# Vision tower with experts: small transfers on another queue, longer pieces of w2, and low parts of w1's second part on GpSimd

## The chip, the cores and the metric

The kernel runs on one core of a Trainium2 chip. The time is the device time of one execution in microseconds (us); the figure for a kernel is the median of its runs. TensorE (PE) multiplies, VectorE (DVE) and ScalarE (ACT) work elementwise, GpSimd (POOL) does elementwise work and issues indirect and accumulating transfers, SyncE (SP) issues plain transfers.

## The reference

64 images of 64x64 become 1024 tokens of 192 values: five shifted copies are concatenated, cut into 16x16 patches, normalised and projected. Then come attention within an image, gated by group weights, and a mixture of 8 experts, of which each token takes two.

```python
h = tok(x)                              # shifted concat, patchify, layernorm, (3840 -> 192)
h = h + attn(layernorm(h))              # scores * group weights, softmax, proj
x = layernorm(h)
v = clip(x @ v_w + v_b, -3, 3)          # one value per token
feats = green_diag(v)                   # a recurrence over the 16 tokens of an image, both ways
comb = top-2 of softmax(x @ gate_w + gate_b), normalised
h1 = gelu(einsum('bnd,edf->bnef', x, w1) + b1)      # E=8, D=192, F=768
y = einsum('bnef,efd->bned', h1, w2) + b2
out = h + einsum('bne,bned->bnd', comb, y) + bk_scale * (clip(feats) @ out_w + out_b)
```

## The kernel before

One program per engine, ordered by hand with semaphores. Its stages follow each other: the tokenizer (until `t_sum`), attention (two halves f of 512 tokens, four tiles of 128 each), the second layer norm with the gate, the tables that sort tokens into blocks of one expert, and the loop over 20 blocks of 128 rows.

**Weights.** w1 has 192 rows per expert: `w1a` (rows 0 to 127) and `w1b` (rows 128 to 191). The product is made in a high and a low part of the weights. A load puts the exact weights into `w1al` or `w1bl` (for `w1bl` twice, on partitions 0 to 63 and 64 to 127); ScalarE writes the rounded, negated high part to `w1ah` or `w1bh` (`high_w1`, L566 and L569, semaphore `a_hi`); then the high part is added to the exact weights, which leaves the low part. Before the change that addition is an accumulating transfer which GpSimd issues for a pair of experts (`low_of_pair`, L384, `d_lo`). `w1bl`'s rows 64 and 65 get the bias (`d_bias`, L411). The memory of `w1bl`'s first two experts is lent to the tokenizer and attention; the other six experts' lies outside it. `w1bl` is loaded by SP at L310, after attention's last projection (`pe_vg` at 2).

**w2** (L322) is loaded by SP into the memory of attention's buffers, `attn`, in eight transfers, one per expert; row `c*128 + p` of an expert goes to partition p as chunk c, so that each piece is a row of 768 bytes.

**SP's order after attention:** `hn2_rows` (the normalised rows, written to memory for the gather) for each half, w2 of two experts, v2 (L330, the gate's value v turned around from 8x128 to 64x16, twice), w2 of six experts, the features z (L338), the output of the base (L343).

**The features.** The recurrence runs as `grow_chain` over 16 steps on `grow` and `slope`. GpSimd does steps 0 to 5, then `tabr`'s second half (L444), then steps 6 to 8 after VectorE's comparisons L1021 (`ON_POOL` is 9); VectorE does the rest after `comb`, and then `features`, which ends with z. z goes by transfer into `rows_last`, which `base(q)` (L1447, q 0 to 3, two tiles each) multiplies by the spectral weights and b2; `add_base` (L1124) adds it to the residual.

**The tables.** L975 compares expert numbers, `M` is their sum, TensorE ranks, VectorE makes slots; `v_blk` releases GpSimd's and ScalarE's halves of `tabr`; L1021 makes sixteen `ohoff`; TensorE's 16 table matmuls (L1374) need all three. From their result come the gather's indices `gid`, then the combination weights `cw` and `comb`, from which GpSimd makes `wtab` (L502, three products).

**The loop.** For a block, `turn_x` turns the gathered rows, ScalarE and VectorE split them into high and low parts (`high_x`, `low_x`), `up` makes two halves of 384 hidden columns in five matmuls each (L1406 to L1413), ScalarE applies GELU (L717), `turn_h` turns six chunks of 128 columns (L1419), VectorE copies them (L1101), and `down` (L1426) multiplies by w2. TensorE's code runs `up` of the next block ahead of `turn_h` and `down`. Before the loop: `up` for block 0, `base(0)` and `base(1)` (which wait for z), `up` for block 1 with block 0's turn between, `turn_x`, `base(2)` and `base(3)`, and the first `down`.

## Time and profile before

| | |
|---|---|
| median of 3 runs | 239.6 us (239.34 to 241.62) |
| the profiled execution | 240.22 us |
| its span | 238.4 us |
| PE busy | 196.8 us (83%) |
| DVE busy | 136.0 us (57%) |
| ACT busy | 94.7 us (40%) |
| POOL busy | 88.3 us (37%) |

The span is what the profiler covers; the execution's time has 1.8 us around it. Times in the rows count from the span's start. A busy share is the part of the span in which an engine worked; it says nothing of who waited. PEclk is the granted TensorE clock as a share of 2.4 GHz, so 0.5 is the 1.2 GHz level.

### The profile page before, as it was taken

To read this page: it belongs to the slowest core of one execution; us is meant where nothing else is said; L and a number is where in the kernel's file an instruction comes from. 1 tells how busy PE (TensorE), PEld (TensorE's weight loads), DVE (VectorE), ACT (ScalarE), POOL (GpSimd) and SP (SyncE) were. 2 spreads that over 40 slices of the span, in tenths; PEclk is the share of its full clock that TensorE was granted. 3 is DMA by queue.
4 is the path that set the end of the run, shared out by engine and by line. 5 is a ranking of instruction groups with operands and counts; after the bars stand their busy time and mean duration, and the time that the engine had idled before them with its cause. 6 is when DMAs were issued, how large, how long until landed. Compare 5 with 4: busy or idle time off the path is not lost.

```text
span 238.4 us, 4112 instructions
## 1 busy us (share of the span) xinstructions
PE 196.8 (83%) x1173; PEld 171.6 (72%) x1174; DVE 136.0 (57%) x440; ACT 94.7 (40%) x217; POOL 88.3 (37%) x117
## 2 busy tenths in 40 slices
PE   8999999769998779300874999999999999999830
PEld 8999984349877475100443999999999999999830
DVE  5899997994588835920692444454445444544500
ACT  2351442689986674100061224334333433343300
POOL 6000061155012014008673036465456545654250
PEclk9999999999999995955598599999999999999995
DMA  6999406936399999999211123322221232224100
GB/s 208 308 367 411 112 0 222 365 78 132 73 220 222 240 213 184 153 236 371 86 34 37 66 82 40 52 33 34 34 33 35 35 46 33 48 35 47 17 5 5
DMA packets 19491, 29.50 MB, mean 124 GB/s; under 512 B 3017, under 2 KB 14279, under 8 KB 19480
## 3 DMA queue, kind: packets, MB, share of 16 engines
q1 hardware_dynamic: 14632, 20.95, 28.7%
q0 software_dynamic: 4848, 8.41, 22.3%
q8 instruction: 6, 0.10, 0.2%
q14 instruction: 5, 0.04, 0.1%
HBM read 21.42 MB, written 3.54 MB: 105 GB/s over the span
## 4 chain that ended last, share of the span: by engine, by line
PE 47%; DVE 25%; DMA 10%; SPq 5%; issue 4%; POOL 3%; ACT 2%; DVEq 0%; POOLq 0%
PE psE L1426 16%; PE psT L1419 5%; DMA v<-vT 5%; PE psT L1406 4%; DVE early L764 3%; DMA attn<-in_mult_w_dram 3%; PE psT L1408 3%; PE psT L1413 3%; PE psT L1412 3%; PE psT L1407 3%; DVE early L778 3%; SPq L322 2%; DVE early L770 2%; DVE bn L842 2%; PE bank L1447 2%
## 5 line engine op out<-in xcount | busy, mean ns | idle before, releaser
L1426 PE MATMUL psE<-attn,qk 128*128 x240 | 43.4, 331 | 1.0 <-DVE qk L1101 1.0
L1426 PEld LDWEIGHTS psE<-attn,qk 128*128 128x128 f32 x240 | 38.5, 190 | 2.4 <-issue 1.5
L717 ACT ACTIVATE qk<-psT 128x384 f32<-128x384 f32 x40 | 19.2, 480 | 50.8 <-PE psT L1419 50.8
L1101 DVE COPY qk<-psT 128x384 f32<-128x384 f32 x40 | 20.5, 553 | 15.4 <-PE psT L1419 15.4
L1193 PE MATMUL psT<-early,X 128*128 128x193 f32 (+1 forms) x128 | 22.2, 327 | 0.0
L1193 PEld LDWEIGHTS psT<-early,X 128*128 128x128 f32 (+1 forms) x128 | 21.1, 190 | 0.0
L1406 PE MATMUL psT<-w1ah,xan 128*128 x40 | 18.0, 449 | 1.3 <-ACT xbh L714 1.2
L459 POOL DMA_INDIRECT xg<-hn_rows,cur x11 | 10.9, 991 | 18.3 <-DVE cur L1119 18.3
L1419 PE MATMUL psT<-cst,qk 128*128 128x128 f32 x120 | 17.0, 279 | 0.0
L1094 DVE SCALAR_TENSOR_TENSOR xal<-bank,xan 128x128 fp32r<-128x128 f32 x21 | 6.1, 292 | 17.6 <-ACT xbb L710 17.6
L534 ACT ACTIVATE early<-X 128x1024 f32<-128x1024 f32 (+1 forms) x8 | 8.5, 1057 | 18.9 <-DVE early L778 10.0
L1419 PEld LDWEIGHTS psT<-cst,qk 128*128 128x128 f32 x120 | 14.9, 144 | 0.7
L459 POOL DMA_INDIRECT xg<-hn_rows,gid x10 | 10.0, 1000 | 14.4 <-PE bank L1400 10.0
L1374 PE MATMUL psT<-shared 128*128 128x52 bf16 x16 | 0.9, 220 | 16.6 <-POOL shared L444 16.6
L479 POOL DMA_INDIRECT out_dram<-bw_sb,cur x7 | 11.1, 1586 | 8.3 <-DVE bw_sb L1114 3.3
L1408 PE MATMUL psT<-w1bl,xbh 66*128 x40 | 14.0, 349 | 0.0
L1413 PE MATMUL psT<-w1bh,xbb 128*128 x40 | 13.9, 347 | 0.0
L1412 PE MATMUL psT<-w1ah,xal 128*128 x40 | 13.8, 346 | 0.0
L1407 PE MATMUL psT<-w1al,xah 128*128 x40 | 13.8, 345 | 0.0
L479 POOL DMA_INDIRECT out_dram<-g_sb,cur x7 | 11.1, 1589 | 6.2 <-issue 3.2
L1374 PEld LDWEIGHTS psT<-shared 128*128 128x128 bf16 x16 | 0.7, 119 | 17.1 <-issue 17.1
L1173 PE MATMUL psT<-offb 128*128 128x512 bf16 x38 | 12.6, 484 | 0.0
(342 smaller groups left out, 447.2 us busy)
## 6 DMA issues: line engine op xcount, KB each, us to landing
attn<-in_w_dram SPq DMA_DIRECT2D x8, 576.0 KB, 8.8
X<-in_pixels_dram SPq DMA_DIRECT2D x6, 512.0 KB, 11.1
w1al<-in_w_dram SPq DMA_DIRECT2D x4, 768.0 KB, 8.1
w1al<-w1ah POOLq DMA_DIRECT2D x4, 768.0 KB, 10.4
w1bl<-in_w_dram SPq DMA_DIRECT2D x8, 384.0 KB, 8.3
attn<-in_mult_w_dram SPq DMA_DIRECT2D x6, 480.0 KB, 10.2
w1bl<-w1bh POOLq DMA_DIRECT2D x4, 384.0 KB, 12.3
X<-in_pixels_dram SPq DMA_DIRECT2D x2, 384.0 KB, 8.0
```

Of the source, the lines that this page charges most:

```text
L459: pool.indirect_dma_start(rows[:, :], None, hn2_rows, bass.IndirectOffsetOnAxis(index, 0)).then_inc(landed, 16)
L479: pool.indirect_dma_start(out, bass.IndirectOffsetOnAxis(index, 0), rows[:, :], None, bounds_check=last_row, oob_is_err=False, compute_op= ...
L717: act.activation(hg[:, part * FH:(part + 1) * FH], (b0, b1)[part][:, 0:FH], ACT.Gelu_apprx_tanh).then_inc(S["a_ge"], 1)
L1101: dve.tensor_copy(hT[:, 3 * part:3 * part + 3, :].rearrange("p c n -> p (c n)"), (b2k, b3)[part][:, 0:FH]).then_inc(S["v_hgT"], 1)
L1193: pe.matmul(tview[:, t // 2, t % 2, 0:D + 1], X[0:k, c, tok(t)], weff[0:k, c, :], start=(i == 0 and t % 2 == 0), stop=(i == CHUNKS - 1), s ...
L1406: pe.matmul(dst, xan[:, :], w1ah[:, bass.ds(e, 1), fs], start=True, stop=False)
L1407: pe.matmul(dst, xah[:, :], w1al.bitcast(F32R)[:, bass.ds(e, 1), fs], start=False, stop=False)
L1408: pe.matmul(dst, xbh[0:HI + 2, :], w1bl.bitcast(F32R)[0:HI + 2, bass.ds(e, 1), fs], start=False, stop=False)
L1412: pe.matmul(dst, xal[:, :], w1ah[:, bass.ds(e, 1), fs], start=False, stop=False)
L1413: pe.matmul(dst, xbb[:, :], w1bh[:, bass.ds(e, 1), fs], start=False, stop=True).then_inc(S[f"pe_up{part}"], 1)
L1419: mm = pe.transpose((b2k, b3)[part][:, (c % 3) * P:(c % 3 + 1) * P], hg[:, c * P:(c + 1) * P], ident)
L1426: mm = pe.matmul(b4[:, 0:D], hT[:, c, :], w2s[:, bass.ds(e * FC + c, 1), :], start=(c == 0), stop=(c == FC - 1))
```

## The change

- hn2_rows and v2 are issued by ScalarE instead of SP: hn2_rows right after each half's `norm_rows`, v2 right after `vT` is written, with the same waits.
- w2 goes to memory with row `p*6 + c` in partition p as chunk c, one piece of 4608 bytes for each partition and expert; all eight transfers follow one another once attention is done. GELU writes `hg` in the matching order: it reads its PSUM half with a step of six and writes six runs of 64. The wait for w2 moves from ahead of the first `up` to ahead of the first `down`.
- `w1bl` of experts 2 to 7 is loaded by SP behind the tokenizer's transfers; experts 0 and 1 where all eight were before.
- The low parts of w1's second part are made by GpSimd, one expert at a time in the order 2 to 7, 0, 1, by an addition (`tensor_tensor`, 64x768), with `p_lo`; the four accumulating transfers go.
- ScalarE's order of `high_w1` changes: the second part's experts 2, 3 after the first `take_weights`, 4 after the second, 5 between the norm's halves, 6, 7, 0, 1 after the second `hnTa`.
- `ON_POOL` is 4. GpSimd does steps 0 to 3 ahead of `tabr` and none after it; VectorE does twelve, with `low_x(0)` between steps 11 and 12 and `low_x(1)` inside `features`. All four `add_base` come in block 0's turn.
- TensorE does the gate's first three tiles, instead of two, ahead of the second half's turns; all four `base` come after block 1's `up` and the next `turn_x`, just ahead of the first `down`.

```diff
-ON_POOL = 9
+ON_POOL = 4
@@ SP
+            def thin_weights(g):
+                for i in range(2):
+                    sp.dma_start(w1bl[i * HI:(i + 1) * HI, 2 * g:2 * g + 2, :],
+                                 w1[2 * g:2 * g + 2, LO:D, :].rearrange("e p f -> p e f")).then_inc(d_wb[g], 16)
+
+            for g in range(1, PAIRS):
+                thin_weights(g)
+
             sp.wait_ge(S["t_sum"], 1)
...
             sp.wait_ge(S["pe_vg"], 2)
-            for g in range(PAIRS):
-                for i in range(2):
-                    sp.dma_start(w1bl[i * HI:(i + 1) * HI, 2 * g:2 * g + 2, :],
-                                 w1[2 * g:2 * g + 2, LO:D, :].rearrange("e p f -> p e f")).then_inc(d_wb[g], 16)
-
-            for f in range(2):
-                sp.wait_ge(S["v_hnb"], f + 3)
-                sp.wait_ge(S["a_hn"], (f + 3) * (HALF - SPLIT))
-                sp.dma_start(hn2_rows[f * HT:(f + 1) * HT].rearrange("(t p) d -> p t d", p=P),
-                             hn[:, half[f], :]).then_inc(S["d_hn2"], 16)
+            thin_weights(0)
+
             sp.wait_ge(S["pe_o"], 2)
             sp.wait_ge(S["p_hb"], 2)
 
-            def second_weights(e):
+            for e in range(E):
                 sp.dma_start(w2s[:, e * FC:(e + 1) * FC, :],
-                             w2[e].rearrange("(c p) d -> p c d", p=P)).then_inc(S["s_w2"], 16)
-
-            for e in range(2):
-                second_weights(e)
-
-            sp.wait_ge(S["a_vT"], 1)
-            for d in range(2):
-                sp.dma_start(v2[d * IMAGES:(d + 1) * IMAGES, :],
-                             vT[:, :].rearrange("t (b n) -> t b n", n=PLACES)).then_inc(S["d_v"], 16)
-            for e in range(2, E):
-                second_weights(e)
+                             w2[e].rearrange("(p c) d -> p c d", c=FC)).then_inc(S["s_w2"], 16)
@@ GpSimd
-            for g in range(PAIRS):
-                low_of_pair(w1bl[0:HI, 2 * g:2 * g + 2, :], w1bh[0:HI, 2 * g:2 * g + 2, :], E + 2 * g + 2)
+            for i, e in enumerate((2, 3, 4, 5, 6, 7, 0, 1)):
+                pool.wait_ge(S["a_hi"], E + i + 1)
+                pool.tensor_tensor(w1bl[0:HI, e, :], w1bl[0:HI, e, :], w1bh[0:HI, e, :].bitcast(F32),
+                                   ALU.add).then_inc(S["p_lo"], 1)
...
-            grow_chain(0, 6)
+            grow_chain(0, ON_POOL)
...
-
-            pool.wait_ge(S["v_tabr"], TOP * TILES)
-            grow_chain(6, ON_POOL)
@@ ScalarE
             take_weights(0)
-            high_w1(8)
-            high_w1(9)
+            high_w1(10)
+            high_w1(11)
             score_exp(1)
             act.activation(warm[:, :], cst[:, C_ONE:C_ONE + 1], ACT.Sqrt)
             take_weights(1)
+            high_w1(12)
             for f in range(2):
                 deviation(f, f + 4)
                 act.wait_ge(S["v_nmr"], f + 3)
                 norm_rows(hb, f)
+                act.wait_ge(S["v_hnb"], f + 3)
+                act.wait_ge(S["a_hn"], (f + 3) * (HALF - SPLIT))
+                act.dma_start(hn2_rows[f * HT:(f + 1) * HT].rearrange("(t p) d -> p t d", p=P),
+                              hn[:, half[f], :]).then_inc(S["d_hn2"], 16)
                 if f == 0:
-                    high_w1(10)
-                    high_w1(11)
+                    high_w1(13)
...
-            for c in range(12, 2 * E):
+            for c in (14, 15, E, E + 1):
                 high_w1(c)
             act.wait_ge(S["pe_vT"], 1)
             act.activation(vT[:, :], b4[0:TILES, 0:P], ACT.Copy).then_inc(S["a_vT"], 1)
+            act.wait_ge(S["a_vT"], 1)
+            for d in range(2):
+                act.dma_start(v2[d * IMAGES:(d + 1) * IMAGES, :],
+                              vT[:, :].rearrange("t (b n) -> t b n", n=PLACES)).then_inc(S["d_v"], 16)
...
             def gelu(part):
-                act.activation(hg[:, part * FH:(part + 1) * FH], (b0, b1)[part][:, 0:FH],
+                rows = slice(part * FH // FC, (part + 1) * FH // FC)
+                act.activation(hg.rearrange("p (c n) -> p c n", c=FC)[:, :, rows],
+                               (b0, b1)[part][:, 0:FH].rearrange("p (n c) -> p c n", c=FC),
                                ACT.Gelu_apprx_tanh).then_inc(S["a_ge"], 1)
@@ VectorE
-            grow_chain(ON_POOL, PLACES)
-            features(lambda: low_x(0))
-            low_x(1)
-            for q in range(2):
-                add_base(q)
+            grow_chain(ON_POOL, 12)
+            low_x(0)
+            grow_chain(12, PLACES)
+            features(lambda: low_x(1))
...
-                    for q in range(2, TILES // 2):
+                    for q in range(TILES // 2):
                         add_base(q)
@@ TensorE
-            gate_logits(range(2))
+            gate_logits(range(3))
             turn_rows(1, 4, b1, "pe_h2T")
-            gate_logits(range(2, HALF)).then_inc(S["pe_gate"], 1)
+            gate_logits(range(3, HALF)).then_inc(S["pe_gate"], 1)
...
-            pe.wait_ge(S["d_lo"], 32 * PAIRS)
+            pe.wait_ge(S["d_lo"], 16 * PAIRS)
+            pe.wait_ge(S["p_lo"], E)
             pe.wait_ge(S["d_bias"], 32)
-            pe.wait_ge(S["s_w2"], 16 * E)
...
-            pe.wait_ge(S["a_combT"], 2)
-            pe.wait_ge(S["v_sw"], 1)
-            pe.wait_ge(S["d_feat"], 32)
-            base(0)
-            base(1)
...
             turn_x(xg[0])
-            for q in range(2, TILES // 2):
-                pe.wait_ge(S["v_out"], q - 1)
+            pe.wait_ge(S["a_combT"], 2)
+            pe.wait_ge(S["v_sw"], 1)
+            pe.wait_ge(S["d_feat"], 32)
+            for q in range(TILES // 2):
+                if q >= 2:
+                    pe.wait_ge(S["v_out"], q - 1)
                 base(q)
             pe.wait_ge(S["v_hgT"], 2)
             pe.wait_ge(S["v_wslot"], 1)
+            pe.wait_ge(S["s_w2"], 16 * E)
             down(e_down)
```

## Rows read from the trace of the kernel before

**Rows 1.** Waits: who waited for whom; us in total, times, longest.
```profile
PE psT L1374 <- POOL shared L444: 16.6, 1, 16.6
```

**Rows 2.** The chain that ended last, in order of time: start, us, what.
```profile
86.08 2.80 SPq L322
...
94.98 11.44 DMA v<-vT
...
125.48 0.55 SPq L338
...
128.68 2.30 PE bank L1447 x8
...
137.69 2.15 PE psE L1426 x12
```

**Rows 3.** The page's slices: GB/s moved in each of 40 slices of 5.96 us.
```profile
GB/s 208 308 367 411 112 0 222 365 78 132 73 220 222 240 213 184 153 236 371 86 34 37 66 82 40 52 33 34 34 33 35 35 46 33 48 35 47 17 5 5
```

**Rows 4.** Timeline, GpSimd: start, us, engine, line, operation, out<-in, shapes, count, idle before.
```profile
31.44 1.70 POOL L370 TENSOR_TENSOR qal<-attn,qah 128x384 fp32r<-128x384 f32 x1 [26.72 <-ACT qbl L541]
...
53.20 3.65 POOL L400 TENSOR_TENSOR hb<-attn,bpr 128x768 f32<-128x768 f32 x2
...
93.03 0.11 POOL L437 MEMSET qk<- 128x5 f32 x1
...
112.87 0.89 POOL L444 TENSOR_TENSOR shared<-shared,cst 128x416 bf16<-128x416 f32 x1
...
121.95 2.81 POOL L502 TENSOR_TENSOR shared<-shared,cwb 128x416 bf16<-128x416 f32 x3
```

**Rows 5.** Timeline, VectorE, beside GpSimd's instructions.
```profile
31.00 3.22 DVE L778 SCALAR_TENSOR_TENSOR early<-early,gb 128x1024 f32<-128x1024 f32 x2
...
122.91 0.91 DVE L1085 TENSOR_SCALAR qk<-qk 64x3 f32<-64x3 f32 x1
123.85 0.94 DVE L1086 TENSOR_SCALAR qk<-qk 64x32 f32<-64x32 f32 x1
```

**Rows 6.** Timeline, ScalarE, attention's end and the gate.
```profile
72.91 1.57 ACT L569 ACTIVATE w1bh<-w1bl 128x768 fp32r<-128x768 f32 x2
...
77.44 0.60 ACT L645 ACTIVATE attn<-psT 128x512 f32<-128x512 f32 x1 [0.95 <-PE psT L1309]
...
86.86 3.03 ACT L569 ACTIVATE w1bh<-w1bl 128x768 fp32r<-128x768 f32 x4
91.20 0.27 ACT L690 ACTIVATE vT<-psE 8x128 f32<-8x128 f32 x1 [1.32 <-PE psE L1360]
```

**Rows 7.** Timeline, VectorE, from attention's end to the features.
```profile
74.47 0.23 DVE L928 TENSOR_TENSOR ct<-ct,cred 128x64 f32<-128x64 f32 x1
...
75.48 0.23 DVE L937 TENSOR_SCALAR cred<-cred,sig 128x4 f32<-128x4 f32 x1
...
79.25 0.17 DVE L847 TENSOR_SCALAR var<-mv 128x4 f32<-128x4 f32 x1
...
83.44 0.17 DVE L847 TENSOR_SCALAR var<-mv 128x4 f32<-128x4 f32 x1
...
92.63 0.36 DVE L975 TENSOR_TENSOR oh<-i,cst 128x64 f32<-128x64 uint32 x2
...
98.76 2.69 DVE L1021 TENSOR_SCALAR shared<-offb,slotf 128x128 bf16<-128x128 bf16 x16 [0.16 <-DVE shared L1016]
...
102.52 0.16 DVE L1033 CAST emap<-emtf 1x26 int32<-1x26 f32 x1
...
117.69 0.23 DVE L1060 TENSOR_TENSOR comb<-combt 128x64 f32<-128x64 f32 x1
...
121.15 0.20 DVE L1075 COPY qk<-qk 64x32 f32<-64x32 f32 x1
```

**Rows 8.** Stretches: busy us of each engine, granted clock, DMA share, GB/s.
```profile
129.00:138.00 9.00, 9.00 (x36) 7.76 (x35) 4.10 (x11) 1.81 (x6) 0.95 (x1) 0.62 0.14 46
```

**Rows 9.** The page's groups: busy, mean ns of one, idle before and releaser.
```profile
L717 ACT ACTIVATE qk<-psT 128x384 f32<-128x384 f32 x40 | 19.2, 480 | 50.8 <-PE psT L1419 50.8
```

More of the change, by code:

```diff
@@ L267, in tower @@
             p_cw pe_wtab v_wslot d_base p_tabr v_gid v_gwm a_vps a_g a_hi v_blk a_tabr a_top v_top a_hn
-            v_nmr v_hnb v_var a_sd v_off pe_sc p_grow""".split()
+            v_nmr v_hnb v_var a_sd v_off pe_sc p_lo p_grow""".split()
         S = {n: sem(n) for n in names}
```

## The prediction

> **What bounds the kernel now.** I read the page's shares first (PE 83% of the span), then the chain that ended last, because an average over stages hides where TensorE waits. From the first `down` at 137.69 us on the loop is TensorE alone, and nothing in the change touches its matmuls. The idle stretch is ahead of it: the table matmuls at L1374 waited 16.6 us for GpSimd's `tabr` product L444 [rows 1]. The chain says why GpSimd was late. SP issued two of w2's pieces, 2.80 us for the first, and only then the small v2 copies, whose 11.44 us ended at 106.42 [rows 2]. GpSimd needs v2 to start `grow_chain`, and `tabr` stands behind six of its steps. The page's slices show the DMA side: w2 alone moved at about 371 GB/s, w1's second part at about 220, and between 29.8 and 35.8 us nothing moved [rows 3]. So there are some 12 us to win between the gate and the tables; the question is what takes the place of the wait.
>
> **Part 1: the small transfers and w2.** hn2_rows and v2 go to ScalarE's queue. Each issue costs ScalarE some 0.4 to 0.6 us by SP's issue of z, 0.55 us [rows 2]; the first hn2 issue lies beside TensorE's transposes, and the second as well. v2 is no longer behind w2's issue. Its landing is bounded by z's copy (issue at 125.48, used by `base` at 128.68: 3.2 us with the issue) and by today's 11.44 us [rows 2]. I take 4, near the lower end: w2 starts after the attention sums instead of at 86.08, is 4.7 MB, takes about 13 us at 371 GB/s [rows 3], and so is nearly done when vT is written, at 91.47 before [rows 6]. w2's own completion is waited for at the first `down`, over 20 us after it has landed: nothing. Its longer pieces could at most raise a rate that was already 371.
>
> **Part 2: w1's second part earlier.** Six of its eight loads (2.4 MB) run at about 220 GB/s, 11 us, behind the tokenizer's transfers, in the stretch where the slices show 112 and 0 GB/s [rows 3]. Cover: the tokenizer's arithmetic. If they spill past it, w1's first part is late by what is over, at most a microsecond. I count 0. The last pair keeps its place.
>
> **Part 3: the low parts on GpSimd.** Four accumulating DMAs go; eight additions of 64x768 come. The nearest row is L400: two additions of 128x768 in 3.65 us, so 1.83 us each, 14.6 us in all [rows 4]. Most of it is on an engine that idles. But it is not free for VectorE. At 31.44 GpSimd's 128x384 subtraction took 1.70 us, nearly twice the 0.91 that L400's rate gives, while VectorE ran two sums with two SBUF operands (31.00 to 34.22): GpSimd waited there. At 122.91 a VectorE multiplication of 64x3 took 0.91 us and its successor 0.94; both end with one of GpSimd's three products that began at 121.95 [rows 4, 5]. So each waits out the other's running instruction where VectorE has two SBUF operands or such a tensor_scalar, and I charge both kinds for the low parts.
>
> The Trainium skill (SBUF — State Buffer, Who interferes with whom) speaks against this change: it has a VectorE instruction with two SBUF inputs contend with every GpSimd instruction that reads SBUF, and the later one blocked for all of the other. The rows show VectorE held only in tensor_scalars; charged for these alone (L937 and the two L847 below) the result would be 3.7 us lower, 230.5, and by the page it is the one that follows.
>
> Where the holds fall, with ScalarE's high parts as the releases (0.83 us each) [rows 6], DVE's rows [rows 7], and 1.83 a low part:
> - Parts for experts 2 and 3 are released by the copies at 72.91 and run 73.8 to 77.7. L928 (74.47) waits to 75.65, +1.2; L937 (75.48, now 76.7) to 77.75, +1.0. Shift 2.2.
> - Expert 4 follows the copy at 77.44, its high part ends at 78.87+2.2, and it runs 81.1 to 82.9. L847 (79.25, now 81.45) waits to 82.9, +1.5. Shift 3.7.
> - Expert 5 may hold the second L847 (83.44) for 0 to 1.83; I take 0.8, somewhat under the middle, as it starts well ahead. Shift 4.5.
> - Four more parts start when the first high part at 86.86+4.5 is done: 92.2 to 99.6. L975's two comparisons (92.63, now 97.1) wait once for 0.65 and once for a whole part, +2.5. Shift 7.0.
> Bounds: nothing (no hold), and 14.6, each part serial with VectorE.
>
> **The tables.** VectorE's sixteen comparisons L1021 ended at 101.45 [rows 7], now 108.45, plus 1 for GpSimd's product of 0.89 and small steps that run beside them [rows 4]: 109.4. GpSimd itself: low parts end at about 99.8; two bias DMAs and four memsets ended 3.2 us after the last high part before (89.9 to 93.14) [rows 4, 6], of which I take 2.4; two slopes and four steps instead of six (6.45 us from v2's landing to L444) [rows 2, 4] take 4.5; 106.7, and after the product 107.6. So VectorE, not GpSimd, releases the table matmuls, and v2, copied out at 91.47+4.5 and landed 4 later, is needed at 102.2: hidden. Table matmuls end at about 109.5.
>
> **After the tables.** Before, they ended at about 114.7 (L444's end plus 0.9) and `comb` at 117.92 [rows 4, 7]. VectorE now must first make the block map, 1.2 us that lay in the wait before (to 102.68) [rows 7], so `comb` comes at 110.6+3.2 = 113.8, 4.1 earlier. From `comb` to the features it took 7.5 us (SP's z at 125.48) [rows 2, 7]. Now: five more steps on VectorE, seven having taken 3.4 (0.48 each) [rows 7], +2.4; the second `low_x` inside the chain, +0.6; and GpSimd's three products (2.81) [rows 4] holding two-operand steps instead of the two held before (about 1.5), +1.3. 11.8 in all, so 125.6: no earlier than before. z takes 3.2 more: 128.8. What `base` waited for it is filled now: `up` of block 1, turn and the next `turn_x` are done under it. After it come four `base` in 2.3 (eight matmuls of two took 2.30 at a granted clock of 0.62, the lower level mostly) [rows 2, 8] to 4.6 us; I take 3.5. The first `down`: 132.3 instead of 137.69, 5.4 earlier.
>
> **GELU's new order.** ScalarE reads PSUM with a step of six elements. 480 ns each, and it waited 50.8 us in 19 blocks for TensorE, 2.7 a block [rows 9]. Bounds: 480, and an estimate of double; at 960 a block pays 1.0 of those 2.7. Nothing in the loop.
>
> **Sum.** The profiled execution took 240.22, its span 238.4. 240.2 - 5.4 = 234.8; the median of the runs shown, 239.6, is 0.6 lower, so **234.2**.
>
> **The rivals.**
> - *The low parts hold nothing ahead of the tables* (they fall between VectorE's instructions). Low parts then end at 95.1, GpSimd's product at 102.9, table matmuls at 103.8, `comb` at 107, and with the same 11.8, 3.2 and 3.5 the first `down` is at 125.5, 12.2 earlier: 227.4. For: many of VectorE's instructions there read PSUM or reduce. Against: the rows at 31 and 122 us.
> - *v2 is as late as before*, because its queue shares the transfer engines with w2: 96+11.4 = 107.4, plus 4.5 and 0.9, tables at 113.7, first `down` about 135.5 to 136: 237.5. Against: w2 has begun earlier and is out of the way. Beside it the Trainium skill (DMA: Bandwidth & Descriptors, Issuing engines are not separate DMA queues) has the rule that another engine's queue only saves issue time; by it the copies would still wait among w2's packets, which is this rival.
> - *Longer holds and the lower clock.* If most parts run serially with VectorE (12 of the 14.6 instead of 7.0), `down` is back at 137.3: 239.2, the same.
> - *Slower: GELU's strided read.* If one GELU takes 2.2 us, two add 3.4 to a block that had 2.7 to spare: 0.7 over, 20 blocks, 15 us lost against 5.4 won, 249. It costs from 1.8 us on and turns the result from about 2.0 on. Against: no row shows a read pattern that costs four times; the trace has no such GELU.
>
> **How the numbers follow.** Holds as priced 0.5; little held 0.22; v2 late 0.1; long holds 0.13; GELU 0.05. Range: the first four reach from 227.4 to 239.2; leaving half of the long holds and of the fastest tail out gives **228 to 238.5**. About 1% is what a measurement of this kernel can tell from no change, so faster is below 237.2: 0.5 + 0.22 + a part of v2 late and long holds, 0.80. Same 0.13, slower 0.07.
>
> **What would show it.** Low parts of about 1.83 us on GpSimd; L928, L937, L847 or L975's successors of 0.6 to 1.9 us instead of about 0.2, ending with a low part; GpSimd's slopes waiting little or nothing for v2; the table matmuls released by VectorE's comparisons at 106 to 111; features at about 125, `base` waiting for z. If VectorE's small instructions keep their durations, the first rival holds; if GpSimd waits for v2 past 103, the second. The loop after the first `down` should take what it takes now.

## The result and the profile after

The changed kernel took 234.53 us (median of 5, 231.24 to 237.22) against 241.46 us before: a ratio of 0.9665 [0.9603, 0.9727]. On two other chips it came to 0.9798 [0.973, 0.9865] and 0.9788 [0.9736, 0.9841]. So it is 2 to 3.4% faster, and single executions of one kernel spread over up to 8 us. Medians are of all runs; ratios and their intervals use fast runs alone, those within 1.5% of the fastest of the same kernel. The profiled execution after the change took 234.53 us with a span of 232.7; before, the span was 238.4.

In the rows below, line numbers are those of the changed kernel unless another is named. First the page's slices (GB/s in each of 40 slices of 5.82 us) and two of its groups:

```profile
GB/s 194 308 362 410 238 231 229 399 153 102 35 138 101 170 167 390 383 20 0 35 17 21 152 17 43 34 37 48 19 51 19 51 33 42 43 37 44 17 5 5
...
L716 ACT ACTIVATE qk<-psT 128x384 f32<-128x384 f32 x40 | 19.2, 479 | 51.2 <-PE psT L1418 49.4
...
L401 POOL TENSOR_TENSOR w1bl<-w1bl,w1bh 64x768 f32<-64x768 f32 x8 | 14.3, 1800 | 11.8 <-ACT w1bh L559 11.8
```

The slices that had 112 and 0 GB/s [rows 3] now have 238 and 231: these are the six early loads. GELU with its step of six takes 479 ns; it took 480 [rows 9]. A low part takes 1.80 us.

GpSimd's timeline (start, us, engine, line, operation, out<-in, shapes, count, idle before and its releaser):

```profile
75.66 3.57 POOL L401 TENSOR_TENSOR w1bl<-w1bl,w1bh 64x768 f32<-64x768 f32 x2 [1.25 <-ACT w1bh L559]
...
82.39 1.80 POOL L401 TENSOR_TENSOR w1bl<-w1bl,w1bh 64x768 f32<-64x768 f32 x1 [3.17 <-ACT w1bh L559]
...
87.43 1.80 POOL L401 TENSOR_TENSOR w1bl<-w1bl,w1bh 64x768 f32<-64x768 f32 x1 [3.23 <-ACT w1bh L559]
...
93.42 7.09 POOL L401 TENSOR_TENSOR w1bl<-w1bl,w1bh 64x768 f32<-64x768 f32 x4 [4.19 <-ACT w1bh L559]
...
102.98 0.28 POOL L432 TENSOR_SCALAR slope<-v 64x16 f32<-64x16 f32 x1
```

VectorE's timeline in the same stretch:

```profile
76.29 1.25 DVE L928 TENSOR_TENSOR ct<-ct,cred 128x64 f32<-128x64 f32 x1
...
78.33 0.92 DVE L937 TENSOR_SCALAR cred<-cred,sig 128x4 f32<-128x4 f32 x1
...
82.79 1.43 DVE L847 TENSOR_SCALAR var<-mv 128x4 f32<-128x4 f32 x1
...
88.24 1.02 DVE L847 TENSOR_SCALAR var<-mv 128x4 f32<-128x4 f32 x1
...
98.92 1.81 DVE L975 TENSOR_TENSOR oh<-i,cst 128x64 f32<-128x64 uint32 x2
...
105.68 3.41 DVE L1021 TENSOR_SCALAR shared<-offb,slotf 128x128 bf16<-128x128 bf16 x16
...
113.23 0.23 DVE L1060 TENSOR_TENSOR comb<-combt 128x64 f32<-128x64 f32 x1
```

Read the two side by side. L847 starts at 82.79, 0.40 us into a low part, and ends at 84.22, when that low part ends (82.39 + 1.80 = 84.19). The other L847 ends at 89.26 (low part: 89.23), L937 at 79.25 (79.23). The same lines took 0.23, 0.23, 0.17 and 0.17 us [rows 7]. The slope line has no idle time in brackets: GpSimd no longer waits for v2. Before, SP's issue of v2 and GpSimd's slope were:

```profile
91.91 5.73 SPq L330 DMA_DIRECT2D v<-vT  x2
...
106.59 0.27 POOL L439 TENSOR_SCALAR slope<-v 64x16 f32<-64x16 f32 x1 [13.46 <-DMA v<-vT]
```

TensorE's timeline, from the tables to the second `down`:

```profile
109.14 0.85 PE L1373 MATMUL psT<-shared 128*128 128x52 bf16 x16 [5.22 <-DVE shared L1021]
...
127.64 3.25 PE L1446 MATMUL bank<-last_w,qk 11*128 11x192 f32 x16 [1.51 <-DMA qk<-z]
130.82 3.70 PE L1425 MATMUL psE<-attn,qk 128*128 x12
...
137.00 2.16 PE L1425 MATMUL psE<-attn,qk 128*128 x12
```

The table matmuls waited 5.22 us for VectorE, where they had waited 16.6 for GpSimd [rows 1]. The first `down` starts at 130.82 instead of 137.69 [rows 2], but takes 3.70 us instead of 2.15 (the granted clock between 130 and 140 us is 0.83, so part of it is at the lower level). It ends 5.3 us earlier, and the span is 5.7 shorter: next to nothing (0.4 us) came from the loop.

### The profile page after: what moved, and what is told of

The parts are those of the page before. It is cut to its first block, busy times and chain, and to the rows that moved or that the text cites. A ratio compares the mean times of both kernels' runs of the same rounds, so it can differ in the third digit from the quotient of the medians.

```text
span 232.7 us, 4112 instructions
## 1 busy us (share of the span) xinstructions
PE 200.4 (86%) x1173; PEld 172.1 (74%) x1174; DVE 144.3 (62%) x450; ACT 94.6 (41%) x217; POOL 96.3 (41%) x106
## 4 chain that ended last, share of the span: by engine, by line
PE 56%; DVE 26%; DMA 6%; ACT 4%; issue 4%; SPq 1%; POOL 1%; DVEq 0%; POOLq 0%
PE psE L1425 17%; PE psT L1418 5%; PE psT L1405 3%; DMA attn<-in_mult_w_dram 3%; PE psT L1411 3%; DVE early L764 3%; PE psT L1412 3%; PE psT L1407 3%; PE psT L1406 3%; DVE early L778 3%; DVE early L770 2%; PE bank L1172 2%; DVE qk L1069 2%; DVE shared L1021 1%; PE bank L1446 1%
## 5 line engine op out<-in xcount | busy, mean ns | idle before, releaser
L1425 PE MATMUL psE<-attn,qk 128*128 x240 | 44.9, 338 | 1.0 <-DVE qk L1101 1.0
L1425 PEld LDWEIGHTS psE<-attn,qk 128*128 128x128 f32 x240 | 39.9, 196 | 2.5 <-issue 1.6
L401 POOL TENSOR_TENSOR w1bl<-w1bl,w1bh 64x768 f32<-64x768 f32 x8 | 14.3, 1800 | 11.8 <-ACT w1bh L559 11.8
L1418 PE MATMUL psT<-cst,qk 128*128 128x128 f32 x120 | 16.3, 272 | 0.0
L1418 PEld LDWEIGHTS psT<-cst,qk 128*128 128x128 f32 x120 | 14.3, 140 | 0.7
L375 POOL DMA_DIRECT2D w1al<-w1ah x4 | 3.7, 925 | 22.1 <-ACT w1ah L556 21.8
```

Of the source, the lines that this page charges most:

```text
L1418: mm = pe.transpose((b2k, b3)[part][:, (c % 3) * P:(c % 3 + 1) * P], hg[:, c * P:(c + 1) * P], ident)
L1425: mm = pe.matmul(b4[:, 0:D], hT[:, c, :], w2s[:, bass.ds(e * FC + c, 1), :], start=(c == 0), stop=(c == FC - 1))
```

## The experiments

All times are medians. "Tables" is the start of the table matmuls in the profiled execution (before: 113.86). "From L925" is the same start counted from the first start of VectorE's reduction L925 in attention (its number shifts by up to four lines in some runs); this takes out how long the tokenizer and the early loads took, which differs by up to 3.6 us between profiles. It was 45.7 before and 39.2 in the profile after, from these two lines:

```profile
68.12 1.03 DVE L925 TENSOR_REDUCE ct<-attn 128x64 f32<-128x512 f32 x1
```

```profile
69.95 1.03 DVE L925 TENSOR_REDUCE ct<-attn 128x64 f32<-128x512 f32 x1
```

"v2" is the time from its first issue to GpSimd's use of it; "at most" where GpSimd came later than v2. The runs stand in three groups, each on one chip with its own runs of the kernel before (240.53, 241.33 and 239.92 us).

| run | what it is | us | ratio to before | tables | from L925 | v2 |
|---|---|---|---|---|---|---|
| e1 | changed kernel | 237.07 | 0.9798 [0.973, 0.9865] | 110.32 | 39.1 | at most 5.2 |
| e2 | before, v2 and hn2 on ScalarE's queue | 240.72 | 0.9992 [0.9941, 1.0043] | 115.75 | 48.0 | 16.2 |
| e3 | changed, low parts by transfer | 240.55 | 0.9932 [0.9873, 0.9992] | 114.37 | 43.6 | 14.2 |
| e4 | changed, low parts in quarters | 234.82 | 0.9661 [0.9572, 0.975] | 108.94 | 39.2 | at most 6.5 |
| e5 | changed, low parts left out | 230.19 | 0.9544 [0.9461, 0.9627] | 104.71 | 35.6 | 5.3 |
| e6 | changed, v2 and hn2 back on SP | 235.74 | no interval | 107.63 | 38.5 | at most 5.3 |
| e7 | changed, thin loads behind | 234.10 | 0.9737 [0.9677, 0.9798] | 106.87 | 39.2 | at most 5.3 |
| e8 | e7 with low parts in halves | 233.04 | 0.9687 [0.963, 0.9744] | 107.84 | 38.8 | at most 6.6 |
| e9 | changed kernel | 235.26 | 0.9788 [0.9736, 0.9841] | 109.59 | 39.2 | at most 4.8 |
| e10 | before, low parts by addition | 234.02 | 0.9759 [0.9707, 0.981] | 109.06 | 41.1 | at most 4.3 |
| e11 | e8 with a shorter GpSimd chain | 233.47 | 0.9718 [0.9657, 0.9778] | 104.75 | 37.1 | 3.1 |
| e12 | changed, w2 in short pieces | 235.59 | 0.9837 [0.9768, 0.9906] | 109.11 | 40.3 | 6.0 |

In the kernel before, the same count gives 14.7 us for v2 (issue at 91.91, slopes at 106.59).

**Which part lets v2 land? e1, e2, e3.** e1 is the changed kernel itself. e2 does the queue move of part 1 alone, and e3 takes back part 3 alone.

> The changed kernel once more, as the one that the three others are compared with. Its five times lay between 231.2 and 237.2 us, with a granted clock of 0.5 between 40 and 44 us in the profiled one. If that fall comes with the loads of w1's second part behind the tokenizer, it stands in this profile again; if it comes and goes by execution, the profile may show 1.0 there and the time is about 232.

In e1's profile the granted clock is 1.0 between 38 and 46 us, so the fall comes and goes by execution; but the time is not the 232 expected. Its profiled execution (238.11 us) was late before that: VectorE's L761 in the tokenizer started at 13.29 instead of 10.43, after 2.12 us of waiting for a load (0.40 in the profile after), and w1's first part was issued at 39.84 instead of 37.00.

```
e2, in the kernel before:
-            sp.dma_start(hn2_rows[...], hn[...])   # and sp.dma_start(v2[...], vT[...])
+            act.dma_start(hn2_rows[...], hn[...])  # and act.dma_start(v2[...], vT[...])
```

> The kernel before, with hn2_rows and v2 on ScalarE's queue and nothing else changed. Theory (v2's place behind w2 was the wait, and nothing behind it is as late): v2 lands about 95 instead of 106.4, the table matmuls end about 103 instead of 114.7, the time falls by 8 to 11 us, to about 230, below the whole change. Rival (the transfer engines are the bound until 114 us): the accumulating transfers of w1's second part and w2 land no earlier than before, the first up at L1406 waits for them to about 110 or later, and the time falls by 2 to 5 us only, to about 236.

GpSimd's timeline of e2 (line 427 is its slope):

```profile
108.50 0.27 POOL L427 TENSOR_SCALAR slope<-v 64x16 f32<-64x16 f32 x1 [15.77 <-DMA v<-vT]
```

The queue alone is worth nothing: v2 was issued at 92.28, while SP was still issuing w2 (79.30 to 111.04), and came at 108.50. GpSimd waited 15.77 us for it, more than the 13.46 of before, and the ratio is 0.9992. Both sides of the expectation had a gain that is not there.

```
e3, in the changed kernel:
-            for i, e in enumerate((2, 3, 4, 5, 6, 7, 0, 1)):
-                pool.tensor_tensor(w1bl[0:HI, e, :], w1bl[0:HI, e, :], w1bh[0:HI, e, :]..., ALU.add)
+            for i, g in enumerate((1, 2, 3, 0)):
+                low_of_pair(w1bl[0:HI, 2 * g:2 * g + 2, :], w1bh[0:HI, 2 * g:2 * g + 2, :], E + 2 * i + 2)
```

> The changed kernel with the low parts of w1's second part made by four accumulating transfers again; all else stays. Theory (GpSimd's additions hold VectorE, 6 to 7 us up to the tables): L928, L937, L847 and L975 are back at about 0.2 us, the table matmuls end 5 to 6 us earlier than in the changed kernel, the time is about 229 if the transfers land before the first up. Rival (the transfers cost as much as the additions): the first up waits for them and the time is the same as the changed kernel's, 234, or more.

GpSimd's timeline of e3:

```profile
108.96 0.27 POOL L430 TENSOR_SCALAR slope<-v 64x16 f32<-64x16 f32 x1 [13.17 <-DMA v<-vT]
```

VectorE's timeline of e3 (its lines stand two below those of the changed kernel):

```profile
77.15 0.22 DVE L926 TENSOR_TENSOR ct<-ct,cred 128x64 f32<-128x64 f32 x1
...
81.93 0.17 DVE L845 TENSOR_SCALAR var<-mv 128x4 f32<-128x4 f32 x1
...
95.84 0.36 DVE L973 TENSOR_TENSOR oh<-i,cst 128x64 f32<-128x64 uint32 x2
```

Everything else of the change is in e3, v2's new queue and w2's early start too, and v2 is as late as ever. At the same time every hold on VectorE is gone: VectorE's comparisons ended at 104.4 (101.68 and 2.69 us), and then the tables waited for GpSimd until 114.37. The GB/s of the slices between 60 and 115 us (40 slices of 1.375 us), first of the changed kernel, then of e3, show what else changes:

```profile
GB/s 0 0 0 12 228 226 118 0 0 143 214 214 215 201 156 6 0 64 302 406 382 383 382 419 406 418 386 366 93 15 36 0 6 0 0 0 0 0 0 77
```

```profile
GB/s 5 0 0 0 40 275 219 50 0 0 214 214 215 214 210 148 85 130 60 286 371 389 274 265 402 385 297 257 269 213 141 290 289 419 290 23 0 0 0 6
```

With the accumulating transfers w2 moves until about 108 us instead of 99 (the median landing of its transfers is 15.1 us instead of 8.0), and v2 came 1 us after that end. So the additions cause the holds, and the accumulating transfers kept v2 out, whichever queue issued it; whether v2 waited for them directly or for the w2 that they slowed down is not separated here. The time is the one of the rival (234 or more), but not by its cause: the tables came late, not the first `up`.

**Part 3 alone, e10, and the queue taken back, e6.** e10 is the kernel before with only the additions put in: v2 on SP between w2's short pieces, GpSimd's chain with its six steps.

```
e10, in the kernel before:
-            for g in range(PAIRS):
-                low_of_pair(w1bl[0:HI, 2 * g:2 * g + 2, :], w1bh[0:HI, 2 * g:2 * g + 2, :], E + 2 * g + 2)
+            for e in range(E):
+                pool.wait_ge(S["a_hi"], E + e + 1)
+                pool.tensor_tensor(w1bl[0:HI, e, :], w1bl[0:HI, e, :], w1bh[0:HI, e, :]..., ALU.add)
```

> The kernel before with its third part alone changed: GpSimd adds the low parts of w1's second part, all transfers stay on SyncE in the old order, w2 in short pieces, GpSimd's chain at its old length. Theory, the accumulating transfers were what held v2: v2 lands within 5 us of its issue though it stands between w2's pieces on the same queue; GpSimd ends its additions at about 100 us, then clears, six steps (6.3 us) and the table product, and the matmuls on the tables start at 109 to 111 against 113.9; the time falls by 2 to 4 us, 0.983 to 0.992 of the kernel before. Rival, the parts work only together: v2 behind w2's pieces lands 10 us or more after its issue, and the time is within 0.5% of the kernel before or above it.

SP's own timeline in e10 (two of w2's pieces, v2, six more pieces), then GpSimd's and TensorE's:

```profile
89.17 1.16 SPq L322 DMA_DIRECT2D attn<-in_w_dram  x2
96.61 1.43 SPq L330 DMA_DIRECT2D v<-vT  x2
98.08 8.23 SPq L322 DMA_DIRECT2D attn<-in_w_dram  x6
```

```profile
100.68 0.11 POOL L439 MEMSET qk<- 128x5 f32 x1
100.88 0.28 POOL L441 TENSOR_SCALAR slope<-v 64x16 f32<-64x16 f32 x1
```

```profile
109.06 0.85 PE L1376 MATMUL psT<-shared 128*128 128x52 bf16 x16 [7.24 <-POOL shared L446]
```

The slope follows the memset at once: v2, issued at 96.61, was there by 100.88. It had the engines almost to itself: w2's first two pieces were through, and between 95.2 and 98 us the slices of e10 below show next to no bytes. The same two issues took SP 5.73 us before and 1.43 here. The tables start 4.8 us earlier, as the theory had it; the time fell by more than the 2 to 4 us that it gave, and the ratio, 0.9759, is within the intervals the same as that of the whole change on the same chip (e9: 0.9788). Part 3 alone brings the gain. What the rest of the change adds at the tables (39.2 us from L925 against 41.1; GpSimd's shorter chain was not tried alone) is gone again by the end of the first `down`: 65.5 us from L925 in e10, 64.6, 65.0 and 66.4 in the three profiles of the changed kernel, where that `down` took 3.29 to 4.21 us and 2.22 in e10. The slices of DMA activity between 88 and 110 us (40 slices of 0.55 us; busy share in tenths, then GB/s) show the two kernels' transfers. Before:

```profile
DMA  9899995458999997999979995689999999999999
GB/s 194 116 138 91 92 110 70 84 130 266 318 353 314 283 277 156 190 142 166 137 91 152 74 68 85 166 130 159 92 145 341 334 362 369 369 376 370 371 373 369
```

e10:

```profile
DMA  0009988999991000000044799999999999999999
GB/s 0 0 11 334 290 144 289 360 346 374 373 314 54 0 0 0 0 0 8 8 49 43 254 370 370 300 116 330 372 228 101 274 369 382 357 367 374 367 373 377
```

Before, the sixteen engines were mostly busy up to 104 us, and yet moved under 200 GB/s in 24 of the first 30 slices; without the accumulating transfers they are either idle or, in most slices in which they are busy, move over 270. A 24 KB bias transfer took 13.1 us to land before and 5.1 in e10.

```
e6, in the changed kernel, in w2's loop on SP (and hn2_rows ahead of it; both gone from ScalarE):
+                if e == 2:
+                    sp.wait_ge(S["a_vT"], 1)
+                    sp.dma_start(v2[...], vT[...])
```

> The changed kernel with hn2 and v2 issued by SyncE again, v2 behind w2's first two pieces. Theory, the transfers in flight decide and not the queue: without the accumulating transfers v2 lands within 5 us of its issue from SyncE too, the matmuls on the tables start within 1 us of the changed kernel's, and the time is within 1% of it; w2's last six pieces are issued some 10 us later and are still in time. Rival, the queue decides: v2 lands 10 us or more after its issue, GpSimd waits 5 us or more for it, and the time is 2 to 4 us above the changed kernel's.

SP's timeline of e6, then TensorE's:

```profile
90.22 0.96 SPq L333 DMA_DIRECT2D attn<-in_w_dram  x2
96.19 1.43 SPq L331 DMA_DIRECT2D v<-vT  x2
97.66 3.29 SPq L333 DMA_DIRECT2D attn<-in_w_dram  x6
```

```profile
107.63 0.85 PE L1375 MATMUL psT<-shared 128*128 128x52 bf16 x16 [5.22 <-DVE shared L1023]
...
125.59 5.06 PE L1448 MATMUL bank<-last_w,qk 11*128 11x192 f32 x16 [1.85 <-DMA qk<-z]
```

Without the queue move v2 is no hindrance either: VectorE releases the tables, and 107.63 is no later than the changed kernel's 109.14. The `base` matmuls took 5.06 us instead of 3.25 (the granted clock between 125.6 and 130.6 us is 0.54 here, nearly all of it the lower level; 0.93 in the profile after between 127.6 and 130.9). The medians, 235.74 against 241.33 before, have a quotient of 0.977, among the changed kernel's 0.966 to 0.980, but without an interval. The rival, that the queue decides, falls by the trace. As in e10, little else moved when v2 was issued.

**What the holds cost: e5 and e4.** e5 leaves out the additions (GpSimd only counts them), so that the low parts of w1's second part are missing from the result.

```
e5, in the changed kernel:
-                pool.tensor_tensor(w1bl[0:HI, e, :], ..., ALU.add).then_inc(S["p_lo"], 1)
+                pool.sem_inc(S["p_lo"], 1)
```

> Leaves out the addition of the low parts of w1's second part (GpSimd only counts them), so nothing of GpSimd stands beside VectorE between 75 and 100 us and no accumulating transfer of that part is in flight. Theory, holds: VectorE's line 928 goes from 1.25 to 0.23 us, 937 from 0.92 to 0.23, 847 from 1.43 and 1.02 to 0.17, the pair 975 from 1.81 to 0.36; the five shifts against the kernel before (1.72, 1.26, 0.84, 1.45, 0.72 = 6.0 us) go, v2 lands within 5 us of its issue because only w2's transfers are beside it, and the matmuls on the tables start about 5 us earlier than 109.1: 0.975 to 0.985 of the changed kernel's time, about 229 us where that has 234.5. Rival, v2 behind w2: with the chain 6 us earlier v2 is issued while w2 is still in flight and lands 12 to 14 us after its issue as in the kernel before; the tables then start at 108 to 109 as now, and the time stays within 1 us of the changed kernel's.

GpSimd's timeline of e5, then TensorE's:

```profile
98.50 0.28 POOL L431 TENSOR_SCALAR slope<-v 64x16 f32<-64x16 f32 x1 [4.52 <-DMA v<-vT]
```

```profile
104.71 0.85 PE L1372 MATMUL psT<-shared 128*128 128x52 bf16 x16 [6.35 <-POOL shared L436]
```

The lines 928, 937 and 847 are back at 0.17 to 0.23 us and the pair 975 at 0.36 (they stand one earlier here). v2, issued at 93.18 while w2 moved at about 400 GB/s, was used 5.3 us later. The slices of e5 between 88 and 110 us (0.55 us each) show that w2 had only 3 us to go by then:

```profile
GB/s 395 408 412 418 406 437 402 416 408 410 390 380 406 370 316 24 8 20 24 22 6 15 0 0 0 0 0 0 0 0 0 0 0 0 0 0 0 126 53 75
```

v2 was used about 2 us after w2's end, and so it was in e11 and e12 (below), where GpSimd waited too. So no run shows v2 behind much of w2 without the accumulating transfers. The tables start 4.4 us earlier than in the profile after (3.6 counted from L925), not 6, because GpSimd now waits 4.52 us for v2. The ratio of 0.9544 lies 0.012 to 0.025 below the changed kernel's three, which are of other chips; on its own chip e7 is 3.9 us slower by the medians. So the additions cost some 3 to 6 us, and their holds sum to 6.0 below.

e4 does the additions in quarters, so that VectorE can wait for a fourth as long at most:

```
-                pool.tensor_tensor(w1bl[0:HI, e, :], ...)
+                for j in range(4):
+                    fs = slice(j * F // 4, (j + 1) * F // 4)
+                    pool.tensor_tensor(w1bl[0:HI, e, fs], ...)
```

> The changed kernel with each of GpSimd's eight additions cut into four of 64x192. Theory (VectorE waits for the end of the running instruction, not for a share of a port): a hold is at most about 0.46 us instead of 1.8; L928, L937 and the two L847 take 0.2 to 0.6 us, L975's pair less than 1, the table matmuls end 3 to 4 us earlier and the time falls by 3 to 4 us against the changed kernel. Rival (the two engines share bandwidth, or VectorE's every instruction meets the next piece): VectorE loses as much in all, GpSimd's additions take longer by their fixed part, and the time is the same or 1 us longer.

VectorE's timeline of e4 (L849 is the changed kernel's L847), then TensorE's:

```profile
81.90 0.21 DVE L849 TENSOR_SCALAR var<-mv 128x4 f32<-128x4 f32 x1
...
86.68 0.26 DVE L849 TENSOR_SCALAR var<-mv 128x4 f32<-128x4 f32 x1
...
97.51 0.78 DVE L977 TENSOR_TENSOR oh<-i,cst 128x64 f32<-128x64 uint32 x2
```

```profile
108.94 0.85 PE L1375 MATMUL psT<-shared 128*128 128x52 bf16 x16 [6.82 <-POOL shared L439]
```

The holds shrink to 0.02 to 0.4 us (two lines more are held, 938 by 0.35 us and 979 by 0.28), and VectorE's comparisons end at 106.66 instead of 109.09. But a low part now takes 2.2 us instead of 1.80 (sixteen pieces of the last four: 8.80 us instead of 7.09), and GpSimd's own chain ends last at the tables. What VectorE won is lost there: the tables start 39.2 us from L925, as with whole additions, and not the 3 to 4 us earlier that the theory gave. The median is 2.25 us below e1's on the same chip; the tables do not explain that.

**What the early loads cost: e7.** The six thin loads are issued right behind w1's first part instead of ahead of it.

```
-            for g in range(1, PAIRS):
-                thin_weights(g)
             sp.wait_ge(S["t_sum"], 1)
             ...                                  # w1's first part
+            for g in range(1, PAIRS):
+                thin_weights(g)
```

> The changed kernel with the six early thin loads issued behind w1's first part instead of ahead of it. Theory, the thin loads delay w1's first part: ScalarE's first high part starts at about 41 us as in the kernel before (42.9 in the changed one), VectorE's line 925 starts 1.5 to 2 us earlier than 69.95, the thin loads still land before 65 us, 10 us ahead of their first reader, and the time is 1.5 to 2 us below the changed kernel's (0.992). Rival, the early 1.8 us are the clock's (granted 0.54 and 0.61 between 38 and 46 us): line 925 starts where it did, and the time is the same.

ScalarE's timeline, first of the changed kernel, then of e7:

```profile
42.86 1.58 ACT L556 ACTIVATE w1ah<-w1al 128x768 fp32r<-128x768 f32 x2 [3.89 <-DMA w1al<-in_w_dram]
```

```profile
40.60 1.58 ACT L555 ACTIVATE w1ah<-w1al 128x768 fp32r<-128x768 f32 x2 [2.39 <-DMA w1al<-in_w_dram]
```

From the first issue of w1's first part to ScalarE's use of it took 4.3 to 4.5 us in the six profiles with the thin loads late or behind (before, e2, e7, e8, e10, e11) and 4.7 to 7.2 in the eight with them ahead. So they do spill onto it. From that issue to the first start of the reduction L925 it took 31.4 us in all five profiles that have the loads late or behind and a granted clock of 1.0 between 38 and 46 us, and 31.4, 31.4, 32.5, 33.5 and 33.6 in the five with them ahead and the same clock there (e1, e12, e5, e4, e9). That is a loss of 0 to 2.2 us. A second loss came with the clock: where it was 0.5 to 0.75 in that stretch (the changed kernel, e3, e6 and e8), the same way took 32.9 to 33.1 us, also in e8, which has the loads behind. Whether the loads make that dip likelier (three profiles of eight against one of six) is open. e7's ratio of 0.9737 lies between the changed kernel's values: the trace shows the effect, the times don't resolve it.

**Halves and a shorter GpSimd chain: e8 and e11.** e8 is e7 with each low part in two additions of 64x384.

```
+                for j in range(2):
+                    fs = slice(j * F // 2, (j + 1) * F // 2)
```

> The changed kernel with the thin loads behind w1's first part and each low part in two additions of 64x384. Theory: the loads give 1.5 to 2 us; a half takes about 0.95 us, so that a hold is at most that: lines 928, 937 and 847 lose about half of their holds, 2 to 3 us of 6.0 in all; the matmuls on the tables start 3.5 to 4.5 us earlier than 109.1, and the time is 0.981 to 0.986 of the changed kernel's. Rival, GpSimd becomes the bound: its own chain (two pieces take longer than one addition, and the rest of its work follows) ends last at the tables, as with quarters, where its table product released them; only the 1.5 to 2 us of the loads are left, 0.992.

TensorE's timeline of e8:

```profile
107.84 0.85 PE L1374 MATMUL psT<-shared 128*128 128x52 bf16 x16 [4.77 <-POOL shared L438]
```

VectorE's comparisons ended at 105.98; GpSimd's product at 107.74 set the tables. The rival, that GpSimd becomes the bound, was right: the tables start 38.8 us from L925, only 0.4 sooner than with whole additions. The time does not decide: the ratio of 0.9687 stands beside 0.9737 for e7 on the same chip and 0.9665, 0.9798 and 0.9788 for the changed kernel on others. e11 then moved GpSimd's four memsets into idle time and its two bias transfers behind the product:

```
+                if i == 4:
+                    pool.memset(rows_last, 1.0)      # and the three memsets of grow
...
-            for i, b in enumerate((b1h, b1l)):       # now behind the tabr product
```

> The kernel with halves and the thin loads behind, and on GpSimd the four clears (0.94 and 0.45 us) in the idle time ahead of the ninth half, the two bias transfers (1.14 us) behind the table product. Theory, GpSimd's chain was what ended last at the tables (its product ended at 107.74 there, VectorE's line 1022 at 105.98): the matmuls on the tables start 1.5 to 2 us earlier, near 106, and the time falls by as much, 0.960 to 0.965 of the kernel before. Rival, VectorE only waits more: the growth steps now stand beside line 1022 and hold it as GpSimd's product did, the tables gain at most 0.5 us, and the time stays at 0.967 to 0.971.

TensorE's timeline of e11:

```profile
104.75 2.19 PE L1373 MATMUL psT<-shared 128*128 128x52 bf16 x16 [3.15 <-DVE shared L1021]
...
111.06 1.87 PE L1380 MATMUL bank<-cst,comb 128*8 128x128 f32 x8 [0.71 <-DVE comb L1060]
```

The table matmuls now start ahead of VectorE's last comparisons (3.33 us, held beside the growth steps; 2.76 in e8) and end at 106.94 instead of 108.69. But 1.4 of these 1.75 us are from the early stretch: L925 starts at 67.69 here and at 69.06 in e8, whose granted clock was 0.61 between 38 and 46 us (1.0 here). Counted from L925 the tables end 0.4 us earlier, and `comb` (VectorE's L1060 starts at 110.78, L1061 of e8 at 111.70) comes 0.5 us later; its turn on TensorE ran 1.87 us instead of 1.31 (the granted clock between 106 and 115 us is 0.50, the lower level throughout, against 0.63 in e8). The time is not lower (0.9718). The theory's gain is in the start of the tables alone; the rival, with at most 0.5 us, was right on their end and on the time.

**The changed kernel again, e9, and w2's pieces, e12.**

> The changed kernel once more, beside the three others of this group. Every theory: 0.966 to 0.980 of the kernel before, the two values that stand so far; the matmuls on the tables start 32.5 to 33.5 us after the reduction of line 925 that starts first minus what the clock adds; between 38 and 46 us the granted clock is 1.0 in some executions and near 0.5 in others, and with it the start of line 925 counted from the first issue of w1's first part moves between 31.4 and 33.5 us.

e9 gave 0.9788, with a granted clock near 1.0 between 38 and 46 us and 33.6 us from the first issue to L925; its holds are those of the profile above to 0.05 us, but for L975 (1.39 instead of 1.81). The expectation's 32.5 to 33.5 us from the first L925 to the tables was a miss: it is 39.1 to 39.2 in all three profiles of the changed kernel.

```
e12, in the changed kernel:
-                             w2[e].rearrange("(p c) d -> p c d", c=FC))
+                             w2[e].rearrange("(c p) d -> p c d", p=P))
     (and GELU reads PSUM in order again)
```

> The changed kernel with w2 in its old layout, short pieces, and the GELU reading PSUM in order. Theory, the longer pieces are worth nothing here: w2 takes more of SyncE's issue time (5.8 against 4.0 us) and lands later, but nothing waits for it before the first down matmuls at 130 us, v2 still lands before GpSimd has ended its additions, GELU stays at 479 to 480 ns, and the time is within 1% of the changed kernel's. Rival, w2's length moves v2: v2 lands after 103 us, GpSimd waits for it, and the tables start 2 us or more later.

GpSimd's timeline of e12:

```profile
103.24 0.31 POOL L432 TENSOR_SCALAR slope<-v 64x16 f32<-64x16 f32 x1 [1.30 <-DMA v<-vT]
```

SP needed 11.9 us to issue the short pieces (4.0 for the long ones), and v2 came 1.3 us too late for GpSimd, whose product then released the tables; they start at 109.11, where e9's start at 109.59, but 1.1 us later counted from L925 (40.3 against 39.2). GELU takes 479 ns in both. The times differ by 0.3 us: the longer pieces are worth 1 us at the tables and nothing that the time resolves.

## Why the prediction was right, and where its reasons were not

The forecast was faster, 234.2 us, in 228 to 238.5. Measured were 234.53, 237.07 and 235.26. By its steps:

- **Part 1, v2's landing.** The size was about right: 4 us were taken, and 3.1 (e11) and 5.3 (e5) measured where GpSimd waited for v2; in the changed kernel it was there when GpSimd came, at most 5.2 after its issue. The reason was not sufficient. The step said that v2 is freed because it is "no longer behind w2's issue" and w2 "so is nearly done". The second came true: w2's transfers ended at about 99 us, 1.2 after v2's issue at 97.80. But it came true by part 3, which the step didn't credit with it. e2 has the queue move, and e3 has that and w2's early start (its issue ended at 90.03, v2's began at 94.72), and v2 is as late as before; in e3 w2 moved until about 108. And neither is needed: in e10 and e6 six of w2's eight pieces are still to be issued when v2 is, and v2 is in time. The working took w2 at 371 GB/s by itself and put at nothing the accumulating transfers, whose landing took 12.3 us each in the same stretch. The second rival, v2 late on a shared set of engines, was therefore the true result of part 1 by itself, though w2 alone does not make it so. By the rule that it named, the Trainium skill (DMA: Bandwidth & Descriptors, Issuing engines are not separate DMA queues), a second issuing engine saves only issue time: e2, with 16.2 us for v2 on another queue, agrees.
- **Part 2.** Counted at 0, at most 1. It cost 0 to 2.2 us by the delay of w1's first part; in the profiled execution L925 started 1.83 later, most of which, by e8, can also be the clock. The gain that would pay for it is not to be seen: e10, without parts 1 and 2 and with GpSimd's longer chain, is as fast.
- **Part 3, the holds.** The mechanism was right, VectorE's instruction ends with GpSimd's, and so were the places. The sizes, as shifts of VectorE's chain: L928 and L937 together 1.72 (2.2 priced), the first L847 1.26 (1.5), the second 0.84 (0.8), L975 1.45 (2.5), L1021 0.72 (1): 6.0 of 8.0. L975's term was mis-sized: the first of its two comparisons waited to the end of the last low part, and none was left for the second. The Trainium skill (SBUF — State Buffer, Who interferes with whom) has two-input instructions contend with GpSimd's reads, and says that tensor_scalars can contend too; here both were held, and the aggregation L845, which ran beside the same low part as L847 (82.38 to 82.76), kept its 0.38 us.
- **The tables.** Forecast to end at 109.5, released by VectorE; they ended at 109.99. That this is so near is luck in part. VectorE's comparisons ended at 109.09 (109.4 forecast) because errors cancelled: 2.0 us of holds too many, against 2.5 not counted, 1.83 from the early stretch and 0.65 in the gate, whose stretch was at a clock of 0.70 (88.2 to 96.9 us; 0.84 before, 83.4 to 90.6); and 0.9 came back that the sum didn't have, since VectorE waited 1.46 us for TensorE's ranks before (L992), while TensorE still did filling work, and 0.58 after. The sixteen table matmuls then took 0.85 us behind the last comparison, for which the forecast had left 0.1.
- **After the tables.** `comb` at 113.46 (113.8 forecast), features 11.0 after it (11.8), z 3.2 (3.2), four `base` 3.25 (3.5): the first `down` at 130.82 instead of 132.3. But that `down` took 1.55 us longer than before, at a granted clock of 0.58 (130.8 to 134.5 us), which the sum had not; its end is 5.3 us earlier, and 5.4 were forecast.
- **GELU** costs nothing (479 ns): the slower rival falls.
- **No holds**, the first rival, would have been 227.4; e5, without the additions, shows 0.9544, about 228.7 on the 239.6 of the sum; there GpSimd waits 4.52 us for v2, which the rival had not.

Several versions lie below the changed kernel by their medians, e4 by 2.25 us against e1, e11 by 1.8 and e10 by 1.2 against e9 on the same chip, e7 and e8 without the changed kernel beside them. The intervals of the ratios overlap, so by how much they beat the changed kernel, if they do, stays open.

## What to carry to other kernels

When a small transfer is late, ask which transfers are in flight beside it, not which queue issued it, and take each suspect away alone: here a queue move looked like the cure, and removing the accumulating transfers was the whole of it. Work given to GpSimd has two prices, its own time and a wait of up to one whole instruction for VectorE at each meeting; smaller pieces cut the second and raise the first, so look which of the two engines ends last. And an idle stretch of the transfer engines is free only if what is put there has ended when the next transfer on the path is issued.

## What the runs showed of the hardware

- With accumulating transfers of 384 KB in flight a 4 KB transfer took 14 to 16 us from issue to use, on SP's queue (before, 14.7) and on ScalarE's (e2 16.2, e3 14.2); without them it took at most 6.6 in every run. They also slowed w2's transfers (median landing 15.1 us in e3, 8.0 in the profile after). Two issues of v2 took SP 5.73 us before and 1.43 in e10, where almost nothing else moved.
- Cutting an addition of 64x768 on GpSimd in four raised it from 1.80 to 2.20 us, in two to 1.92 (e8: eight halves in 7.69 us).
- The granted clock varies between executions of one kernel in the same stretch (38 to 46 us: 0.57 in the profile after, 1.0 in e9), and 1.7 us go with it there (e8 at 0.61 against e7 at 1.0, 33.1 and 31.4 us to L925). Four `base` took 3.1 us at a granted clock of 1.0 (e8, e9) and 5.1 at 0.54 (e6). How much of the spread between executions this makes is not shown; in e1 a late first load cost another 2.8 us.
